# Head loop of a fused attention kernel on block-diagonal keys: what the change does to the time

**Profile.** How to read it: one execution, slowest core, us unless ns; L and a number is a source line. 1 busy time by engine, 2 the same in 40 slices (tenths; PEclk the granted TensorE clock), 3 DMA queues, 4 the chain that set the end, 5 groups by cost and what they waited for, 6 DMA issues and landing times.

```text
span 123.6 us, 1923 instructions; the slowest of 8 cores (121.4 to 123.6 us)
## 1 busy us (share of the span) xinstructions
PE 113.3 (92%) x607; PEld 79.7 (64%) x612; DVE 76.4 (62%) x197; ACT 70.7 (57%) x127; POOL 28.9 (23%) x41
## 2 busy tenths in 40 slices
PE   6989999898999799999999999969983999999990
PEld 2534566354545478888888898425862787888880
DVE  0464678445997637965956865848589077953401
ACT  4059336384766099395585775787890197572210
POOL 8511903070443000040421412400013021421000
PEclk9999999999999999999999999999998699999999
DMA  3899939999529980005999999999800000000001
GB/s 107 156 302 314 326 107 287 343 345 355 192 36 318 219 278 8 0 0 178 277 268 293 306 294 313 325 316 362 296 11 0 0 0 0 5 5 0 0 0 42
DMA packets 6786, 21.58 MB, mean 175 GB/s; under 512 B 884, under 2 KB 1784, under 8 KB 6776
## 3 DMA queue, kind: packets, MB, share of 16 engines
q1 hardware_dynamic: 6632, 21.32, 55.9%
q10 hardware_dynamic: 144, 0.13, 0.3%
HBM read 21.32 MB, written 0.13 MB: 174 GB/s over the span
## 4 chain that ended last, share of the span: by engine, by line
PE 84%; DVE 5%; issue 4%; ACT 4%; ACTq 0%; DVEq 0%
PE ps L889 27%; PE ps L910 18%; PE ps L689 12%; PE ps L735 7%; PE ps L899 5%; PE ps L767 4%; PE ps L750 2%; PE ps L703 2%; DVE neg_max L524 1%; ACT L486 1%; ACT w_hi L364 1%; PE ps L780 1%; PE ps L856 1%; DVE x L641 1%; PE ps L793 1%
## 5 line engine op out<-in xcount | busy, mean ns | idle before, releaser
L290 POOL TENSOR_TENSOR w_lo<-raw,w_hi 128x512 fp32r<-128x512 f32 x19 | 24.4, 1288 | 80.7 <-ACT w_hi L364 66.7
L290 DVE TENSOR_TENSOR w_lo<-raw,w_hi 128x512 fp32r<-128x512 f32 x33 | 26.3, 834 | 6.9 <-ACT w_hi L364 6.8
L364 ACT ACTIVATE w_hi<-raw 128x512 fp32r<-128x512 f32 x48 | 27.8, 623 | 0.0
L910 PE MATMUL ps<-w_down,unitT 128*128 128x256 f32 (+1 forms) x104 | 24.5, 380 | 0.0
L689 PE MATMUL ps<-zeros 128*128 128x512 bf16 x66 | 21.2, 416 | 2.4 <-DVE zeros L538 1.2
L628 DVE SCALAR_TENSOR_TENSOR arena<-arena,rout,ps 128x96 f32<-128x96 f32 (+12 forms) x59 | 15.2, 325 | 11.4 <-ACT arena L445 9.5
L889 PE MATMUL ps<-w_hi,hT_hi 128*128 128x512 f32 (+1 forms) x52 | 18.6, 439 | 2.5 <-issue 2.4
L910 PEld LDWEIGHTS ps<-w_down,unitT 128*128 128x128 f32 (+1 forms) x104 | 18.8, 190 | 2.4 <-issue 0.3
L524 DVE TENSOR_REDUCE neg_max<-ps 128x2 f32<-128x512 f32 x16 | 11.1, 693 | 9.6 <-PE ps L735 9.6
L889 PE MATMUL ps<-w_lo,hT_hi 128*128 128x512 f32 (+1 forms) x52 | 16.5, 399 | 0.0
L889 PE MATMUL ps<-w_hi,hT_lo 128*128 128x512 f32 (+1 forms) x52 | 16.5, 399 | 0.0
(11 more groups left out here) (149 smaller groups left out, 107.7 us busy)
## 6 DMA issues: line engine op xcount, KB each, us to landing
raw<-in_weights SPq DMA_DIRECT2D x26, 512.0 KB, 8.3
w_down<-in_weights SPq DMA_DIRECT2D x13, 512.0 KB, 7.9
late<-in_late SPq DMA_DIRECT2D x1, 242.0 KB, 3.7
gather<-in_gather SPq DMA_DIRECT2D x1, 144.0 KB, 10.3
proj<-in_proj ACTq DMA_DIRECT2D x1, 131.0 KB, 2.8
x<-in_x SPq DMA_DIRECT2D x1, 128.0 KB, 2.6
mem<-in_mem SPq DMA_DIRECT2D x1, 128.0 KB, 2.7
out_x<-x SPq DMA_DIRECT2D x1, 128.0 KB, 1.9
```

What stands on the lines that cost most here:

```text
L290: eng.tensor_tensor(piece("lo", j, p), piece("raw", j, p), piece("hi", j, p).bitcast(F32), ALU.subtract).then_inc(lo_done[who], 1)
L364: high = Splitter(act, "A", lambda o, i: act.activation(o, i, ACT.Copy))
L910: m = pe.matmul(ps_acc, unitT[0:n, j % 2, u], w_down[0:n, j % DOWN_RING, w], start=(j == first and c == 0), stop=(j == last and c == chunk ...
```

**Old kernel.**

| | before |
|---|---|
| time, median of 3 runs | 125.31 us (125.28 to 125.44) |
| the profiled execution's own time | 125.38 us |
| its span (slowest core, core 2; all cores 121.4 to 123.6) | 123.6 us |
| TensorE busy | 113.3 us (92%) |
| VectorE, ScalarE, GpSimd busy | 76.4, 70.7, 28.9 us |
| granted TensorE clock, each 5 us stretch from 0 to 45 us | 1.00 |
| chain of waits, by engine | PE 84%, DVE 5%, issue 4%, ACT 4% |
| dummy matmuls (L689), whole kernel | 66 in the groups list, 21.2 us busy, 12% of the chain |
| maxima (L524) | 16, 11.1 us busy, 693 ns each |
| first and last score matmul of the head loop start | 9.68 us and 35.79 us |

**Reference program.**

```python
def reference(x, ctx, mask, mask2, ...):
    x = x + xattn0(layernorm(x), ctx, mask, mask, ...)   # 16 heads of 8 features; the part that changes
    x = x + moe0(layernorm(x), ...)                      # 16 experts, top 4, and a shared expert
    x = x + xattn1(layernorm(x), ctx, mask2)             # one head
    x = x + moe1(layernorm(x), ...)                      # 32 experts, top 8
    return x

def xattn0(target, source, target_mask, source_mask, ...):
    # x and ctx are (8, 128, 256); SIZE 128, HEADS 16, HEAD_DIM 8, t = s = 256
    q, k, v = W @ target + bq, W @ source + bk, W @ source + bv     # each with its own W
    dot = einsum('bhdt,bhds->bhts', q, k) / sqrt(HEAD_DIM)
    m = target_mask[:, :, :, None] * source_mask[:, :, None, :]
    dot = m * dot - (1 - m) * 1e6
    return einsum('bhts,bhds->bhdt', softmax(dot) * m, v)
```

**Change tried.** The keys of a quad are laid out block-diagonally: `k_bd[:, c, g, :]` holds the keys of head slot g in its own 32 partitions and zeros in the other 96. A score matmul now contracts over all 128 partitions. One matmul of 512 columns gives the scores of two heads for one half of the queries (for the maxima); for the exponentials two matmuls of 256 columns give those of two heads for one half of the keys. GpSimd clears the blocks (four memsets of 128x1024). For the first two quads ScalarE writes blocks 0 and 3 and VectorE blocks 1 and 2 straight from PSUM, instead of a copy to `k_st`; for the other two VectorE writes `k_st` as before and GpSimd copies the four blocks, between its weight pieces. The `values` step of two heads' halves now comes two steps after its exponentials instead of four, and the dummy matmuls are other in number and place: 2 in each of the first eight steps of the loop and 1 in each of steps 16 to 19 (20 in all), where there were 19 in steps 0 to 8 and 18 in the later ones; ahead of the loop 5 instead of 7. The statistics of `mem` move into the loop.

```diff
-WARM_START, WARM_PROJ, WARM_HEAD, WARM_LATE = 9, (2, 2, 3), (2, 2, 2, 3, 2, 2, 2, 2, 2), 2
+WARM_START, WARM_PROJ, WARM_EARLY, WARM_HEAD = 9, (2, 1, 2), 2, 1
-VALUES_LAG = 4
+VALUES_LAG = 2
-FILL_AFTER = {1: (2, 3), 4: (4, 5), 8: (6, 7)}
+FILL_AFTER = {0: (2, 3), 3: (4, 5), 7: (6, 7)}
+DIRECT_BLOCKS = 2
+PAIR = 2
+POOL_AFTER_BLOCKS = (0.5, 1)
...
+        def unit_of(i):
+            c, at = divmod(i, PER)
+            return (c, *divmod(at, PAIR))
+        def block_of(c, g):
+            return k_bd[g * SLOT:(g + 1) * SLOT, c, g, :]
+        def direct_block(c, g):
+            r = slice(g * SLOT, (g + 1) * SLOT)
+            return block_of(c, g), ps_fill(2 * c)[r, :], proj[r, AT_CK:AT_CK + 1]
...
 # GpSimd
-            for _ in split(pool, "P", pool.tensor_copy):
-                pass
+            low = Splitter(pool, "P", pool.tensor_copy)
+            for c in range(DIRECT_BLOCKS, QUADS):
+                pool.memset(k_bd[:, c, :, :].bitcast(F32), 0.0).then_inc(A["cleared"], 1)
+                pool.wait_ge(A["cleared"], c + 1)
+                pool.wait_ge(A["stacked"], stacked(2 * c))
+                for g in range(PER):
+                    pool.tensor_copy(block_of(c, g), k_st[g * SLOT:(g + 1) * SLOT, c, :]).then_inc(A["blocks_P"], 1)
+                pool.wait_ge(A["blocks_P"], PER * (c - DIRECT_BLOCKS + 1))
+                low.until(POOL_AFTER_BLOCKS[c - DIRECT_BLOCKS])
+                if low.made:
+                    pool.wait_ge(lo_done["P"], low.made)
+            low.until(GROUPS)
...
 # ScalarE
-            stack(0)
-            stack(1)
+            for c in range(DIRECT_BLOCKS):
+                act.wait_ge(A["cleared"], c + 1)
+                act.wait_ge(A["filled"], 2 * c + 1)
+                for g in (0, 3):
+                    dst, src, const = direct_block(c, g)
+                    act.activation(dst, src, ACT.Identity, bias=const).then_inc(A["blocks_A"], 1)
+                    if g == 0:
+                        stack(2 * c + 1)
...
 # VectorE
-                dve.tensor_reduce(neg_max[:, c % 2, :, g * SLOT + ROW_MAX], ps[4 + i % 2][:, :].rearrange("p (t s) -> p t s", t=KT),
+                dve.tensor_reduce(neg_max[:, c % 2, t, :].rearrange("p (g n) -> p g n", g=PER)[:, pair * PAIR:(pair + 1) * PAIR, ROW_MAX],
+                                  ps[4 + i % 2][:, :].rearrange("p (g s) -> p g s", g=PAIR),
...
+            def blocks(c):
+                dve.wait_ge(A["cleared"], c + 1)
+                dve.wait_ge(A["filled"], 2 * c + 1)
+                for g in (1, 2):
+                    dst, src, const = direct_block(c, g)
+                    dve.tensor_scalar(dst, src, const, None, ALU.add).then_inc(A["blocks_V"], 1)
...
 # TensorE
-            def scores(for_max, for_exp):
...
+            def scores_for_max(i):
+                c, t, pair = unit_of(i)
...
+                if i >= 2:
+                    pe.wait_ge(A["max"], i - 1)
+                pe.matmul(ps[4 + i % 2][:, :], q_st[:, c, t * P:(t + 1) * P], k_bd[:, c, pair * PAIR:(pair + 1) * PAIR, :],
+                          start=True, stop=True).then_inc(A["s1"], 1)
+            def scores_for_exp(i):
+                c, s, pair = unit_of(i)
...
+                for g in range(PAIR):
+                    m = pe.matmul(ps_exp(i)[:, g * D:(g + 1) * D], k_bd[:, c, pair * PAIR + g, s * P:(s + 1) * P], q2_st[:, c % 2, :],
+                                  start=True, stop=True)
+                m.then_inc(A["s2"], 1)
...
 # with_maxima
-                pe.wait_ge(A["max"], PER * (c + 1))
+                pe.matmul(o, ident_r[:, :], q_st[:, c, :], start=True, stop=False, skip_group_check=True)
                 for t in range(KT):
-                    ts = slice(t * P, (t + 1) * P)
-                    pe.matmul(o[:, ts], ident_r[:, :], q_st[:, c, ts], start=True, stop=False)
-                    m = pe.matmul(o[:, ts], neg_max[:, c % 2, t, :], ident, start=False, stop=True)
+                    pe.wait_ge(A["max"], PER * c + PAIR * (t + 1))
+                    m = pe.matmul(o[:, t * P:(t + 1) * P], neg_max[:, c % 2, t, :], ident, start=False, stop=(t == KT - 1),
+                                  skip_group_check=True)
...
 # the loop of TensorE
-                if v < 0:
-                    stay_warm(WARM_HEAD[i], 3)
-                elif v < LAST_VALUES:
-                    if v % 2 == 0:
-                        values(v // PER, v % PER // 2)
-                    if i > MEM_AFTER:
-                        pe.wait_ge(B["memT"], 1)
-                    if i != MEM_AFTER:
-                        stay_warm(WARM_LATE, 0)
...
+                if v > 0 and v % PAIR:
+                    values(*unit_of(v)[:2])
+                if i == HEADS:
+                    pe.wait_ge(B["memT"], 1)
+                if v <= 0:
+                    stay_warm(WARM_EARLY, 3)
+                elif HEADS <= i < HEADS + LAG - 1:
+                    stay_warm(WARM_HEAD, 0 if i == HEADS else 5)
+                if m >= 0 and m % PER == 0:
+                    scores_for_exp(m)
+                if i == HEADS + LAG - 2:
+                    pe.wait_ge(LD["gather"], 16)
                     gather_sums(0)
-            gather_values(0)
+                    gather_values(0)
+            values(QUADS - 1, KT - 1)
             gather_sums(1).then_inc(A["sums"], 1)
             gather_values(1).then_inc(A["gathered"], 1)
```

More of the change, by code:

```diff
@@ L65 @@
 ACT_FILLS = 4
-FILL_AFTER = {1: (2, 3), 4: (4, 5), 8: (6, 7)}
+FILL_AFTER = {0: (2, 3), 3: (4, 5), 7: (6, 7)}
+DIRECT_BLOCKS = 2
+PAIR = 2
 COPIES_OF = {"k": ((0, 1), (2,)), "q": ((0, 2), (1,))}
 SELECTORS = [(kind, low) for kind in "kq" for low in range(2)]
-V_AFTER = 6
+V_AFTER = 5
 MEM_AFTER = 13
-LAST_VALUES = 10
 HALF_COPIED_AT = 11
@@ L162, in program @@
         k_st = sb("k_st", [P, QUADS, D], F32R)
+        k_bd = sb("k_bd", [P, QUADS, PER, D], F32R)
         q_st = sb("q_st", [P, QUADS, D], F32R)
@@ L203, in program @@
         ps_sum = ps[0][:, 0:KT * HEADS].rearrange("p (t n) -> p t n", t=KT)
-        ps_o, ps_by_sum = ps[5][:, 0:D], ps[4][:, 0:D]
+        ps_o, ps_by_sum = ps[2][:, 0:D], ps[4][:, 0:D]
         ps_turn, ps_logits = ps[2][:, 0:D], ps[2][:, D:D + E1]
@@ L215, in program @@
             sem(n) for n in ("zeroed", "consts", "ident_ready", "mask_ready", "sel_ready", "routers_split"))
-        names = ("proj", "high", "low", "filled", "stacked", "v_done", "v_ready", "s1", "max", "q2_built", "q2_ready", "s2", "exp", "pv", "half_copied", "sums", "gathered", "by_sum", "spread")
+        names = ("proj", "high", "low", "filled", "stacked", "v_done", "v_ready", "cleared", "blocks_A", "blocks_V", "blocks_P", "s1", "max", "q2_built", "q2_ready", "s2", "exp", "pv", "half_copied", "sums", "gathered", "by_sum", "spread")
         A = {n: sem("a_" + n) for n in names}
@@ L228, in program, with stacked @@
         N_CONST = 6 + QUADS + 2
+        def stacked(n):
+            return n // 2 + 1 if n < ACT_FILLS else n - 1
         block = ctx.enter_context(nc.Block())
@@ L245, in ps_exp, with pair_of @@
             return ps[6 + i % 2 if i < HEADS - 2 else 4 + i % 2]
+        def pair_of(buffer, n, g):
+            return buffer[:, n, (g % PAIR) * D:(g % PAIR + 1) * D]
+        def unit_of(i):
[6 more added lines that the diff above has]
+            return block_of(c, g), ps_fill(2 * c)[r, :], proj[r, AT_CK:AT_CK + 1]
         def slots_of(n):
@@ L297, in __init__ @@
             def __init__(self, eng, who, copy):
-                self.steps, self.who, self.at = split(eng, who, copy), who, 0
+                self.steps, self.who, self.at, self.made = split(eng, who, copy), who, 0, 0
             def until(self, groups):
@@ L306, in until @@
                         next(self.steps)
+                        self.made += 1
                 self.at = max(self.at, end)
@@ L336, in _ @@
             link.aside(pool.memset(ones_row[:, :], 1.0))
-            link.aside(pool.memset(v_pad[:, :, :], 0.0))
             link(pool.memset(half_rows[:, :, :], 0.0))
+            link.aside(pool.memset(mask_lhs[:, :], 0.0))
+            pool.memset(k_bd[:, 0, :, :].bitcast(F32), 0.0).then_inc(A["cleared"], 1)
+            link(pool.memset(v_pad[:, :, :], 0.0))
             for half in range(2):
@@ L344, in _ @@
             link.aside(pool.memset(neg_max[:, :, :, :], 0.0))
-            link(pool.memset(mask_lhs[:, :], 0.0))
             link(pool.memset(mask_lhs[:, :].rearrange("p (g n) -> p g n", g=PER)[:, :, ROW_MASK], 1.0))
             assert link.n == N_CONST
+            pool.memset(k_bd[:, 1, :, :].bitcast(F32), 0.0).then_inc(A["cleared"], 1)
             pool.wait_ge(LD["proj"], 16)
@@ L417, in _ @@
                     exp(m)
-                for n in FILL_AFTER.get(i, ()):
-                    if n < ACT_FILLS:
-                        stack(n)
                 if m == HALF_COPIED_AT:
@@ L519, in maximum @@
             def maximum(i):
-                c, g = divmod(i, PER)
-                if c >= 2 and g == 0:
```

(73 more changed lines are left out.)

**Forecast.** The prediction took the head loop to be bound by TensorE's own order of work; -5.1 - 0.5 + 1.0 + 0.7 + 0.3 = -3.6 us, or somewhat better where waits overlap, gave 121.2 us, range 119.0 to 123.6.

**Effect.** Faster: a run takes 2.6% less time than it did.

The changed kernel takes 122.16 us (median of 4 runs, 121.91 to 122.73) against 125.33 us before: a ratio of 0.9742, with a 95% interval of 0.9725 to 0.9759. Ratios are taken from undisturbed executions alone, so that they can differ a little from the quotient of two medians; where an experiment itself lowers TensorE's clock, all its executions count and no ratio is given. The forecast was 121.2 us, 119.0 to 123.6.

What follows compares the result with a forecast made beforehand.

Steps and rivals of the forecast that it cites:

- TensorE's own order bounds the loop, and the expert layers move forward whole: Head loop: TensorE's chain of score matmuls and dummies runs nearly without a gap; the expert layers behind simply start earlier.
- Nineteen dummies are worth 5.1 us: In and ahead of the head loop: 19 fewer dummies on TensorE's path, 0.54 us a pair, save about 5.1 us.
- The scores cost 1 us more: Head loop: a step's score matmuls go from 0.43 us to 0.46 to 0.66 us, charged 1 us for sixteen steps.
- Earlier values save 0.5 us in the tail: Tail of the head loop: with `values` earlier, half of the last 1.07 us leaves, 0.5 us saved.
- 0.7 us for VectorE setting the end of the stage: End of the head stage: VectorE's 0.76 us slack may vanish and its block writes and statistics enter the loop; 0.7 us charged.
- 0.3 us for late blocks from GpSimd: Head loop: GpSimd has the last quad's blocks ready about when the loop asks for them; 0.3 us added.
- The rival: Loop steps 8 to 15: without dummies TensorE waits, its granted clock falls to half, 126.5 us; chance of slower 0.10.

**Why the prediction was right in its range and wrong in some of its terms.**

**The main cause.** The kernel became 3.2 us faster (125.33 to 122.16 us) because 19 dummy matmuls were taken off TensorE's path in and ahead of the head loop: with all of them put back into the changed kernel it takes 124.84 us, 0.9977 of the kernel before (0.9952 to 1.0003). What the block-diagonal keys do is make this possible. The old kernel with the same few dummies takes 133.2 us: its granted clock falls from 1.00 to 0.50 between 24 and 30 us, in seven of eight cores of the profiled execution. The one core there that kept its clock spans 118.8 us, against 121.4 us for a full-clock core of the kernel before and 118.1 to 118.5 us for those of the changed kernel. So the new order saves little beyond the dummies: some 0.5 us with its earlier `values`, where the interval still includes no difference, and an estimated 1.1 us without them, as those cost 0.6 us.

**Why the clock holds: shown in part.** When the old kernel kept all 37 of its loop dummies and only their width went from 128 to 32 partitions, the clock fell to 0.50 in five of eight cores although TensorE was shown busy for 5.00 of 5.00 us, and the time was 136.18 us. That points at the partitions over which the matmuls contract and not at waits alone, though narrow dummies also ran beside the scores and shortened the steps. The changed kernel without any loop dummy lost its clock in the first steps of the loop in seven of eight cores, in a stretch in which TensorE was busy 3.76 of 5 us, but had it back by 20 us, within the loop, and took 121.77 us, as much as with them. The Trainium skill, in "TensorE: Matmul & The Clock Gate", section "What's actually happening", says that the throttled clock is the default and that activity releases it; the return to 1.00 by 20 us agrees. Its section "Why this matters for your kernels" adds that a matmul over 32 partitions takes as long as one over 128; the traces agree, with 0.59 us for two dummies of 512 columns over 32 partitions and 0.60 us for two over 128. Equal in time, they were not equal for the clock. With score matmuls over 64 partitions, beside dummies over 128, the clock held at 1.00 to 45 us in all eight cores of the profiled execution; in another execution of that kernel one core averaged 0.931 (130.33 us), untraced. The changed order also waits less for VectorE's maxima than the old one with few dummies, and no run separates that from its full partitions, so the reason stays argued in part.

**TensorE's own order bounds the loop, and the expert layers move forward whole: right.** The long expert stretch began 3.11 us earlier and 77.4 us were left behind it in both traces.

**Nineteen dummies are worth 5.1 us, at 0.54 us a pair: mis-sized, 2.7 us.** The price was read from pairs between narrow matmuls in the old chain, and it was taken that nothing fills their place. Beside a matmul over all partitions a pair costs 0.45 us in the changed chain. The greater part is the second: with the old dummies back, the chain holds 4.8 us more of them, but 2.0 us less of three other things. These are waits for two copies of the queries on ScalarE (none against 0.78 us), score rows (8.48 against 9.25 us) and first matmuls of the steps that put the maxima into the queries (0.48 against 0.88 us).

**The scores cost 1 us more: right in the chain, but not a loss in the end.** The chain's score rows went from 8.16 us to 4.88 + 4.37 = 9.25 us; with the old dummies back they are 8.48 us, so 0.8 us of the rise goes with the missing dummies and not with the layout. At the same time 1.40 us of maxima left the chain, and with equal dummies the kernels take about equal time. With 64 partitions instead of 128 each maximum's matmul took 0.43 us instead of 0.23 between the same dummies, and the kernel 123.83 us.

**Earlier values save 0.5 us in the tail: wrong in sign.** With `values` put back to four steps behind the exponentials the kernel takes 121.55 us, 0.6 us less than the changed one. The tail waits for ScalarE's last exponential (0.61 us on the chain), and late values are work that fills this wait: with them late, 24 values matmuls ran back to back in 1.48 us and the wait was off the chain. The tail from the last scores to ScalarE's copy behind it was 1.50 us so, and 1.38 us with eight matmuls and the wait, while the loop ahead of it was some 0.8 us shorter.

**0.7 us for VectorE setting the end of the stage and 0.3 us for late blocks from GpSimd: not incurred.** VectorE still waited 0.87 us for the sums, and GpSimd's blocks were ready 3.3 and 2.6 us before their first use.

**The rival, a clock that falls to half once dummies are gone, for 126.5 us: it did not happen here.** The granted clock was 1.00 through the loop. The rival would have been right for the old layout, at 133.2 us. The prediction gave no reason why the layout should matter to the clock, so that its sum could stand at all was luck in this respect.

If they add up, the terms come together as -2.7 us of dummies, +0.6 us of earlier values and about -1.1 us left; the forecast's sum was -3.6 us, and its 121.2 us took 0.5 us more off without a term for it. So the time came near by luck in part: the dummies and the values were put 3.5 us too favourably together, and the charges of 2.0 us for scores, VectorE and GpSimd stood where about 1.1 us was saved. Of that, 0.39 us is a shorter wait of VectorE behind the loop (0.93 to 0.54 us, in all eight cores). Another PSUM bank in the old kernel left it at 0.94 us, so the bank alone is not its cause; what is stays open. The rest was not taken apart.

**What to carry to other kernels.**

Before dummy matmuls are taken out, or narrow matmuls are added, read the granted clock of that stage in every core: here a loop in which TensorE was shown busy throughout still lost its clock when its dummies went from 128 to 32 partitions. A layout that fills the array with zeros may save little by itself and still pay, by making dummies unnecessary. A dummy's price is read from the wait that would stand in its place, and work that ends a stage is best left where the stage waits for another engine.

**What the runs showed of the hardware.**

- With the loop's dummies over 32 partitions instead of 128, and TensorE shown busy for 5.00 of 5.00 us, the granted clock fell from 1.00 to 0.50 in five of eight cores within the first steps and stayed there through the loop (136.18 us); with the same dummies over 128 partitions it held 1.00 in all eight (125.33 us).
- The cores of one execution part: with few dummies in the old layout they spanned 118.8 to 131.4 us with the same program.
- Between dummies over 128 partitions, a 512-column matmul over 64 partitions took 0.43 us of the chain, and over 128 partitions 0.23 us.
